# Expert mixing by seven block products per pair of token tiles, in six passes

**Profiler page.** The page is one execution under the profiler, slowest core; times in us unless marked ns, Lnnn a source line. Parts: engine busy times, 40 slices in busy tenths (PEclk is TensorE's granted clock), DMA queues, the critical chain, the costliest instruction groups (busy, mean ns, idle before and its releaser), DMA issues.

```text
span 4454.6 us, 55055 instructions; the slowest of 8 cores (4436.8 to 4454.6 us)
## 1 busy us (share of the span) xinstructions
PE 4350.7 (98%) x20840; PEld 1983.2 (45%) x20840; DVE 1738.8 (39%) x2138; ACT 787.4 (18%) x1289; POOL 325.1 (7%) x346
## 2 busy tenths in 40 slices
PE   6999999999999999999999999999999999899998
PEld 3444444444444444444444444444444444344443
DVE  1100000012222222225655645444444477456654
ACT  2000000024444444412122000000000000122232
POOL 0100000000000000000000000000000000133353
PEclk9999999999999999999999999999999999899999
DMA  8833511143112511166766654142112132233324
GB/s 244 151 76 76 103 49 38 38 86 85 57 57 60 130 40 53 55 153 189 216 173 178 152 120 117 39 95 58 39 40 68 40 105 71 65 124 98 99 93 137
DMA packets 270517, 430.74 MB, mean 97 GB/s; under 512 B 14227, under 2 KB 152852, under 8 KB 263012
## 3 DMA queue, kind: packets, MB, share of 16 engines
q1 hardware_dynamic: 218020, 315.54, 22.4%
q0 software_dynamic: 47760, 90.71, 12.3%
q10 hardware_dynamic: 4480, 20.97, 1.3%
HBM read 383.00 MB, written 118.10 MB: 112 GB/s over the span
## 4 chain that ended last, share of the span: by engine, by line
PE 90%; DVE 3%; DMA 3%; issue 1%; ACT 1%; SPq 1%; DVEq 0%; ACTq 0%; POOLq 0%
PE pE L1347 29%; PE pQU L664 20%; PE pP L524 20%; PE pO L1682 10%; PE pW L987 5%; DMA y_s<-abuf 1%; DVE abuf L1106 1%; DMA ybf_s<-abuf 1%; DMA kst<-wkT 1%; PE pS L1569 1%; PE pS L1593 1%; PE pS L1634 1%; PE pS L1596 1%; PE pAO L1623 1%; PE pKV L539 1%
## 5 line engine op out<-in xcount | busy, mean ns | idle before, releaser
L1347 PE MATMUL pE<-arena,ybf 128*128 128x512 bf16 x4096 | 886.8, 379 | 0.0
L1347 PEld LDWEIGHTS pE<-arena,ybf 128*128 128x128 bf16 x4096 | 400.1, 98 | 479.5
L1682 PE MATMUL pO<-waoT,arena 128*128 128x512 bf16 x2048 | 511.8, 380 | 0.0
L987 PE MATMUL pW<-ou,arena 128*128 128x512 bf16 x2048 | 451.6, 379 | 0.9 <-ACT uf L706 0.9
L1376 DVE TENSOR_TENSOR wstage<-pE,wrt 128x1024 bf16<-128x1024 f32 x192 | 235.0, 1224 | 549.9 <-PE pE L1347 549.6
L609 DVE CAST vtmr<-pP 128x1024 bf16<-128x1024 f32 x64 | 78.4, 1225 | 782.8 <-PE pP L524 782.8
L1798 ACT ACTIVATE pt<-pS 128x512 bf16<-128x512 f32 (+2 forms) x144 | 80.2, 559 | 1405.7 <-PE pS L1599 1354.5
L1384 DVE TENSOR_REDUCE accf<-wstage 128x128 f32<-128x1024 bf16 x168 | 319.1, 1900 | 18.7 <-DVE wstage L1376 1.8
L987 PEld LDWEIGHTS pW<-ou,arena 128*128 128x128 bf16 x2048 | 197.2, 98 | 262.1 <-issue 32.9
L1682 PEld LDWEIGHTS pO<-waoT,arena 128*128 128x128 bf16 x2048 | 198.2, 98 | 234.1 <-issue 8.0
L524 PE MATMUL pP<-ar0a,xb 128*128 128x512 bf16 x1024 | 233.6, 388 | 18.1 <-ACT ar0a L463 18.1
(11 more groups left out here) (200 smaller groups left out, 3794.5 us busy)
## 6 DMA issues: line engine op xcount, KB each, us to landing
ybf<-ybf_s SPq DMA_DIRECT2D x60, 1024.0 KB, 6.5
xb<-xbf_s SPq DMA_DIRECT2D x24, 2048.0 KB, 8.2
xs<-x_fm SPq DMA_DIRECT2D x128, 256.0 KB, 4.8
ys<-y_s SPq DMA_DIRECT2D x128, 256.0 KB, 2.8
z_fm<-a SPq DMA_DIRECT2D x64, 512.0 KB, 3.1
y_s<-abuf SPq DMA_DIRECT2D x56, 512.0 KB, 8.4
xbf_s<-xb SPq DMA_DIRECT2D x8, 2048.0 KB, 8.7
oub_s<-oust SPq DMA_DIRECT2D x64, 256.0 KB, 2.4
```

Of the source, the lines that this page charges most:

```text
L987: mm = e.matmul(pW[:, n % 4, :], arena0[:, j, k * 128:(k + 1) * 128], ou[c % 2][:, j, :], start=(j == 0), stop=(j == NCH - 1))
L1347: mm = e.matmul(pPE[x % 3][:, nn * 512:(nn + 1) * 512], ybf[i % 3][:, j, (g % 2) * 128:(g % 2 + 1) * 128], wpart(pi, hf, j, nn), start=(j ...
L1682: mm = e.matmul(pO2[:, n % 2, :], arena0[:, ei, k * 128:(k + 1) * 128], waoT(c)[:, ei, :], start=(ei == 0), stop=(ei == E - 1))
```

**Old kernel.**

| what | value |
| --- | --- |
| time, median of 3 runs (lowest, highest) | 4770.03 us (4454.36, 5356.97) |
| profiled execution: time | 4456.18 us |
| profiled execution: span of the slowest core | 4454.6 us |
| granted TensorE clock, all cores | 0.991 to 0.992 |
| PE busy | 4350.7 us, 98% |
| VectorE, ScalarE, GpSimd busy | 1738.8, 787.4, 325.1 us |
| the 6144 matmuls of the mixing (L1347) | 886.8 + 226.3 + 222.5 us busy |
| chain that ended last | PE 90%, of it L1347 29% |

**Reference program.**

```
x = layernorm(x + attn(x));  x = layernorm(x + ffn(x))
def ffn(x):                       # 16 experts, head size 128; causal over the sequence
    w = routing weights, one per token and expert
    def mix(proj):                                   # proj: [16, 2048, 128]
        pe = einsum('nc,ech->neh', x, proj)          # all 16 experts for every token
        return einsum('ne,neh->nh', w, pe)
    q, k, v = mix(q_proj), mix(k_proj), mix(v_proj)
    ao = softmax(causal(q k^T / sqrt(128))) v
    return einsum('enh,ehc->nc', einsum('ne,nh->enh', w, ao), o_proj)
```

**Change tried.** A pair of token tiles (256 tokens, A) times one set of eight experts (1024 columns, B) over D = 2048 was eight products of quarters: tokens in two halves, D in two halves, columns in two halves. Now seven such products are computed (each eight matmuls of 128x512), of sums and differences of the quarters of A (`ysum`, four per pair: two by GpSimd, two by VectorE) and of B (`tset` and one quarter of `wset` overwritten, once per pass). The products accumulate in five PSUM banks; ScalarE copies four intermediate results out with the routing weights as scale, one expert of 128 columns at a time, VectorE weights three, and a reduction over 16 (first tile) or 12 (second tile) terms per head column finishes each tile. The first three pairs of pass 0 stay plain. Six passes (q, k, v, each in two sets of eight experts) replace the three; `y` is loaded 96 times instead of 60. The partial sum of every tile is kept in float32 between the two passes of a projection. The columns of the three projections are reordered on the host so that four experts stand side by side for each head column. The centering of `oproj` moves to the K,V stage, is stored in bf16 to HBM and loaded again at the end of the mixing. Buffers of the last stage are placed elsewhere.

```diff
+            def oproj_in(h):
+                if h > 0:
+                    e.wait_ge(s_oc, h)
+                    e.dma_start(opc_s[h - 1], opcb[:]).then_inc(s_opw, 16)
+                if h < E:
+                    e.dma_start(opst[:], oproj_h[:, h, :]
+                                ).then_inc(s_opl, 16)
...
+                if 16 <= G <= 48 and G % 2 == 0:
+                    oproj_in((G - 16) // 2)
                 if G == 33:
...
+            def center(h):
+                e.wait_ge(s_opl, 16 * h + 16)
+                e.reduce_sum(osum[:, h:h + 1], opst[:],
+                             axis=AX.X).then_inc(s_os, 1)
+                e.wait_ge(s_os, 2 * h + 1)
+                e.tensor_scalar(omean[:, h:h + 1], osum[:, h:h + 1],
+                                1.0 / D, None, ALU.mult).then_inc(s_os, 1)
+                e.wait_ge(s_os, 2 * h + 2)
+                if h > 0:
+                    e.wait_ge(s_opw, 16 * h)
+                e.tensor_scalar(opcb[:], opst[:], omean[:, h:h + 1], None,
+                                ALU.subtract).then_inc(s_oc, 1)
...
+                if 17 <= G <= 47 and G % 2 == 1:
+                    center((G - 17) // 2)
...
+        NPL = 3
+        NX = 96
+        NW = NX - NPL
...
+        def y_quarter(x, a, b):
+            return ybf[x % 3][:, 8 * b:8 * b + 8, 128 * a:128 * a + 128]
+        def w_quarter(ps, a, b):
+            return wset[ps % 2][:, 8 * a:8 * a + 8, 512 * b:512 * b + 512]
+        def load_w_part(e, ps, g):
+            src = fmap(pallh[("pallq", "pallk", "pallv")[ps // 2]])
+            c = ps % 2 * 1024
+            e.dma_start(wset[ps % 2][:, 4 * g:4 * g + 4, :],
+                        src[:, 4 * g:4 * g + 4, c:c + 1024]
+                        ).then_inc(s_wl[ps % 2], 16)
+        def wait_w(e, ps):
+            e.wait_ge(s_wl[ps % 2], 64 * (ps // 2 + 1))
+        def sum1(e, w):
+            e.tensor_tensor(ysum[:, 0, :, :], y_quarter(w + NPL, 1, 0),
+                            y_quarter(w + NPL, 1, 1), ALU.add
+                            ).then_inc(s_yp, 1)
+        def sum3(e, w):
+            e.tensor_tensor(ysum[:, 2, :, :], y_quarter(w + NPL, 0, 0),
+                            y_quarter(w + NPL, 1, 0), ALU.subtract
+                            ).then_inc(s_yp, 1)
...
+            for m in range(56):
+                store_yb(m)
+            e.wait_ge(s_wg, 128)
+            for g in range(2):
+                load_w_part(e, 1, g)
+            wait_w(e, 0)
+            t = tset[0]
+            e.tensor_tensor(t[:, 0, :, :], w_quarter(0, 0, 1),
+                            w_quarter(0, 0, 0), ALU.subtract
+                            ).then_inc(s_tp, 1)
+            e.wait_ge(s_tp, 1)
+            e.tensor_tensor(t[:, 1, :, :], w_quarter(0, 1, 1),
+                            t[:, 0, :, :], ALU.subtract).then_inc(s_tp, 1)
+            e.wait_ge(s_tp, 2)
+            e.tensor_tensor(t[:, 2, :, :], w_quarter(0, 1, 0),
+                            t[:, 1, :, :], ALU.subtract).then_inc(s_tp, 1)
+            e.wait_ge(s_yst[2], 192)
+            e.wait_ge(s_ybs[2], 192)
+            wait_y(e, NPL)
+            sum1(e, 0)
+            sum3(e, 0)
+            for g in range(2, 4):
+                load_w_part(e, 1, g)
+            for m in range(56, 64):
+                store_yb(m)
...
+                    plain_mix(e, g // 2)
...
+        def tok_w(g, c):
+            return wrt[:, g, c:c + 4].rearrange(
+                "p (o e) -> p o e", o=1).broadcast_to([128, 128, 4])
+        def by_expert(ps_tile):
+            return ps_tile.rearrange("p (h e) -> p h e", e=4)
+        def plain_mix(e, t):
+            e.wait_ge(s_pe, t + 1)
+            if t > 0:
+                e.wait_ge(s_pr, t)
+            for hf in range(2):
+                e.tensor_tensor(
+                    wstage[:, :, 4 * hf:4 * hf + 4],
+                    by_expert(pPE[t % 3][:, hf * 512:hf * 512 + 512]),
+                    tok_w(t, 4 * hf), ALU.mult).then_inc(s_pm, 1)
+            e.wait_ge(s_pm, 2 * t + 2)
+            e.reduce_sum(
+                acc[:, t, :].rearrange("p (b o) -> p b o", o=1),
+                wstage[:], axis=AX.X).then_inc(s_pr, 1)
...
+            def product(w, k, ps, dst, lhs, rhs, start):
+                for j in range(8):
+                    mm = e.matmul(dst[:], lhs[:, j, :], rhs[:, j, :],
+                                  start=(start and j == 0), stop=(j == 7),
+                                  skip_group_check=True)
+                mm.then_inc(s_p[k], 1)
...
+            for t in range(2, 2 * NPL):
+                plain_tile(e, t)
+            for w in range(NW + 1):
+                x = w + NPL
+                ps, v = x // 16, w - 1
+                pv = (x - 1) // 16
+                if w < NW:
+                    wait_y(e, x)
+                    if w == 0:
+                        e.wait_ge(s_mm1, 16)
+                        e.wait_ge(s_s2, 8)
+                    if w >= 2:
+                        e.wait_ge(s_xm, w - 1)
+                    product(w, 1, ps, pXX[w % 2], y_quarter(x, 0, 0),
+                            w_quarter(ps, 0, 0), True)
+                if w > 0:
+                    e.wait_ge(s_sb, w)
+                    e.wait_ge(s_yp, 2 * w)
+                    product(v, 7, pv, pXX[v % 2], ysum[:, 2, :, :],
+                            w_quarter(pv, 0, 1), False)
+                if w in trans_at:
+                    transposes(trans_at[w])
+                if w < NW:
+                    if w == 0 or x % 16 == 0:
+                        e.wait_ge(s_tp, 3)
+                        e.wait_ge(s_td, 4 + 16 * ps)
+                    if w >= 2:
+                        e.wait_ge(s_ym, w - 1)
+                    elif w == 0:
+                        e.wait_ge(s_pm, 4 * NPL)
+                    e.wait_ge(s_yp, 2 * w + 1)
+                    product(w, 5, ps, pYY[w % 2], ysum[:, 0, :, :],
+                            tset[ps % 2][:, 0, :, :], True)
+                    e.wait_ge(s_sa, w + 1)
+                    e.wait_ge(s_yv, 2 * w + 1)
+                    product(w, 6, ps, pXX[w % 2], ysum[:, 1, :, :],
+                            tset[ps % 2][:, 1, :, :], False)
+                if w > 0:
+                    e.wait_ge(s_sd, w)
+                    product(v, 4, pv, pXX[v % 2], y_quarter(x - 1, 1, 1),
+                            tset[pv % 2][:, 2, :, :], False)
+                if w < NW:
+                    if w > 0:
+                        e.wait_ge(s_zm, w)
+                    product(w, 2, ps, pZ, y_quarter(x, 0, 1),
+                            w_quarter(ps, 1, 0), True)
+                    e.wait_ge(s_sf, w + 1)
+                    e.wait_ge(s_yv, 2 * w + 2)
+                    product(w, 3, ps, pYY[w % 2], ysum[:, 3, :, :],
+                            w_quarter(ps, 1, 1), False)
...
+        def ac_mix(e):
+            def copies(src, dst, s0, g, c, done):
+                for i in range(4):
+                    op = e.activation(dst[:, :, s0 + i],
+                                      by_expert(src[:])[:, :, i], AF.Copy,
+                                      scale=wrt[:, g, c + i:c + i + 1])
+                op.then_inc(done, 1)
+            e.wait_ge(s_ln, 128)
+            for w in range(NW + 1):
+                x = w + NPL
+                c, g = x // 16 % 2 * 8, 2 * (x % 16)
+                cv, gv = (x - 1) // 16 % 2 * 8, 2 * ((x - 1) % 16)
+                v = w - 1
+                if w < NW:
+                    e.wait_ge(s_p[1], w + 1)
+                    if w >= 2:
+                        e.wait_ge(s_r1, w - 1)
+                    copies(pXX[w % 2], wst1[:, w % 2], 8, g, c, s_sa)
+                if w > 0:
+                    e.wait_ge(s_p[7], w)
+                    copies(pXX[v % 2], wst2[:, v % 2], 4, gv + 1, cv + 4,
+                           s_sd)
+                if w < NW:
+                    e.wait_ge(s_p[5], w + 1)
+                    if w >= 2:
+                        e.wait_ge(s_r2, w - 1)
+                    copies(pYY[w % 2], wst2[:, w % 2], 8, g + 1, c + 4, s_sf)
+                    e.wait_ge(s_p[6], w + 1)
+                    copies(pXX[w % 2], wst1[:, w % 2], 12, g, c + 4, s_sb)
+        def po_mix(e):
+            for w in range(NW):
+                x = w + NPL
+                ps = x // 16
+                if w > 0:
+                    e.wait_ge(s_p[7], w)
+                    sum3(e, w)
+                if w + 1 < NW:
+                    e.wait_ge(s_p[5], w + 1)
+                    e.wait_ge(s_yv, 2 * w + 1)
+                    wait_y(e, x + 1)
+                    sum1(e, w + 1)
+                if 1 <= ps <= 4 and 1 <= x % 16 <= 4:
+                    if x % 16 == 1:
+                        e.wait_ge(s_p[4], 16 * ps - NPL)
+                    load_w_part(e, ps + 1, x % 16 - 1)
         def ve_mix(e):
-            for x in range(4, len(items)):
-                mix(e, x)
+            def weigh(src, dst, g, c, done):
```

(170 more changed lines are left out.)

317 lines of the change are left out of this document (121 added, 196 removed).

**Effect.** New time over old: 0.9681, so faster.

| what | before | after |
| --- | --- | --- |
| time, median (lowest, highest), 4 runs each | 4626.39 us (4454.36, 5356.97) | 4770.82 us (4323.20, 5064.73) |
| ratio of the runs with an undisturbed clock, 95% interval | | 0.9681, 0.9605 to 0.9757 |
| 6144 and 5400 matmuls of the mixing, core 6 before, core 0 after: from the end of the stage ahead to the last product | 1347.5 us | 1226.9 us |
| span of these cores | 4454.6 us | 4331.5 us |

The kernel became 3.2% faster. The medians do not compare the kernels: three of the four runs of the changed kernel had a lower granted TensorE clock on one die or both (0.83 to 0.93) and took 4618.6 to 5064.7 us, and two of the four of the old one took 4770.0 and 5357.0, so only runs and cores without it are compared.

The account below looks back on a forecast made before the run. TensorE was taken to bound the mixing, with the other engines fitting in the 12.1 us of a pair. The sum was 4456.2 - 161 + 18 + 12 = 4325 us, range 4290 to 4400.

Parts of the forecast that it names:

- the first term of the sum: Whole kernel: the 4456.2 us of the kernel before, from which the forecast subtracted and added its other terms.
- 161 us removed on the path: Mixing on TensorE: 5400 matmuls instead of 6144, the 744 removed at 216.5 ns each saving 161 us.
- ScalarE 4.4 us a pair of tiles: Mixing, beside TensorE: 16 copies at 0.28 us, 4.4 us of the 12.1 us of a pair.
- GpSimd 4.8 us a pair: Mixing, beside TensorE: two sums of 1024 elements at twice the 1.19 us of 512, 4.8 us a pair.
- VectorE 8.8 us a pair, 11.2 in the second half of a pass: Mixing, beside TensorE: weightings, reductions, sums and small additions take 8.8 us; up to two weight sums make it 11.2.
- the way to a slower kernel that the prediction named: Mixing on VectorE: slow reductions 6.65 us, strided weightings 4.1, 14.7 us a pair, kernel near 4555 us; slower 0.06.
- It fits, barely: Mixing: VectorE's 8.8 us, 11.2 in second halves of passes, fits in the 12.1 us of a TensorE pair.
- 18 us in the opening: Start of mixing: TensorE idle 18 us, as the first fifth product waits for VectorE's six plain tiles and four weight sums.
- 12 us of waits at the passes: Mixing, at passes: VectorE's work barely fits a pair, so some waits show, some 12 us.
- The centering in the K,V stage is free: K,V stage: the centering moved there costs nothing, as VectorE has room.

**Why the prediction was right in its sum and wrong in its range and some terms.**

The main cause of the outcome is the smaller number of matmuls. The mixing runs 5400 of 128x512 instead of 6144 on an engine that had no idle time, and at 215.8 ns each the 744 removed are 161 us. With one product put back in every pair of tiles and all else as changed, the kernel took 4475.5 to 4480.1 us, 0.55% more than before the change (4449.8 to 4457.1 us) and some 153 us more than the changed kernel (4321.2 to 4331.0 us, all at a clock of 0.988 or more). So the seven products are the whole gain, and everything else that the change brought costs about 24 us.

The step that failed is the first term of the sum. The forecast of 4325 us, 4290 to 4400, started from the 4456.2 us of one execution with a clock of 0.991 to 0.992 on all cores and put the cost of a lower clock at nothing, without a reason, although the three times of before ran from 4454 to 5357 us. Of the first four runs of the changed kernel one had a clock of 0.988 to 0.990 on all cores and took 4323.20 us. The others had 0.83 to 0.93 on one die or both and took 4618.6, 4923.0 and 5064.7 us, and the median, 4770.82 us, lies 371 us above the range. In the profiled one cores 0 to 3 took 4312 to 4332 us at 0.988 to 0.989, cores 4 to 7 4580 to 4617 us at 0.920 to 0.926, with the same program. Why the clock is lower in some executions stays open. Of the sum of the changes the total came near: 4325/4456.2 = 0.971 was forecast, measured 0.968 (0.9605 to 0.9757) at the higher clock.

Point by point:

- *161 us removed on the path.* Right, as the kernel with eight products shows.
- *ScalarE 4.4 us a pair of tiles.* Mis-sized: its busy time is 9.2 us. The copies of 128 columns were taken at the 0.28 us of a contiguous one; with every fourth column read and every sixteenth or twelfth written they took 1.03 to 1.09 us each and, overlapping, start every 0.57 us. It stayed hidden in 12.1 us.
- *GpSimd 4.8 us a pair.* Measured 2.33 + 2.18 = 4.5 us.
- *VectorE 8.8 us a pair, 11.2 in the second half of a pass, where it also forms sums of weights.* The reductions came out as forecast (2.29 + 1.75 us against 4.0), so the way to a slower kernel that the prediction named, a reduction at the old 1.9 us for 1024 elements, did not happen; nor did the strided weightings slow down (0.68 us). For that way the prediction reckoned 14.7 us a pair and 4555 us; with sums of weights in only five of the six passes, as the kernel has them, its own terms give 14.5 us and some 4540. The sums were not 1.2 us each but 0.68 us alone and 1.9 to 2.6 us while GpSimd worked on its own. In the second halves the total still came out, 11.2 us, by luck, as short and long sums even out. The additions of the float32 partial sums, set at 0.3 us, took 0.76 to 0.96 us each, two in every pair of the odd passes, whose first halves have 10.1 to 10.5 us a pair and not 8.8. With GpSimd's sums cut to an eighth VectorE's second sum took 0.70 us, and the kernel was not faster. The Trainium skill, SBUF — State Buffer, in "SBUF: two separate sides", says of the pair of ports that VectorE and GpSimd share that it "is an **exclusive lock**, not a bandwidth split", held for the whole instruction; for two-source VectorE operations against GpSimd ones that read SBUF the traces here agree, 0.68 against up to 2.61 us for the same sum.
- *It fits, barely.* It fits: at seven products TensorE is the slowest. With 49 matmuls in a pair instead of 56 the kernel gained only 63 to 81 us of the 140 us removed. Most pairs then took 11.1 us instead of 10.6, with a wait of 0.3 us for ScalarE's copies, though ScalarE was busy for only 9.2 of them. TensorE waited 22.6 us more for VectorE's weightings, nearly all at the fourth and sixth pair of a pass, where a weight load holds up a load of `y`, and with it the sums of GpSimd and VectorE. So ScalarE's copies, in their order between the products, and these loads stood next in line, and not VectorE's work in the second halves.
- *18 us in the opening.* The term of the sum that was furthest off: the wait named was there, but not the other. Against the same work before, the opening lost 27.4 us: 73.9 us to the end of the six plain tiles where the old kernel took 58.1, and 16.8 us for the first 24 matmuls of the products instead of 5.2. In the latter is the predicted wait for VectorE's weight sums, 8.6 us. Not foreseen were 12.1 us more of waiting for the first load of `y` (15.9 against 3.8 us): GpSimd issues two weight loads at the same moment, and `y` lands after 18.1 us, where the old kernel's loads of the same stretch took 9.5. Moved behind GpSimd's weight sums, these loads cost TensorE's start nothing (wait 4.4 us), but the kernel took 4318.5 to 4323.6 us as before: the 8.7 us won up to the first second product were lost behind it again, all but 1.6, since the loads then met the next loads of `y`. Put into the second and third pair they did so a third time, 4322.1 to 4322.9 us.
- *12 us of waits at the passes.* The size was near, the place wrong. The 92 pairs behind the first second product took 1126.6 us on core 0 where 92 x 12.085 are 1111.8, 14.8 us more. Of these 4.3 are at the second pair (2.4 us of wait for `y` and the slow matmuls behind it), 3.5 are waits for VectorE at the fourth and sixth pairs of passes, and 3.5 are sixteen groups of transposes of q and k, which the old mixing has too; most of the rest is 0.02 to 0.03 us in every pair. Another 2.8 us, for ScalarE, stand before the last product.
- *The centering in the K,V stage is free.* The profiles agree: on cores 0 to 3 the stage ahead of the mixing ended at 2422.0 to 2430.7 us before and at 2418.6 to 2435.3 after. It was not tried by itself.

The sum of the changes thus held with errors that partly cancel. On the two cores compared it is 161 - 27.4 - 14.8 - 2.8 us, and 3.5 us of a shorter last stage (669.3 against 672.8 us) and 4.9 us that the old mixing had lost behind its first six tiles, less 0.9 us by which the stage ahead ended later: 123 us, as their spans differ by 123.1. The executions at the higher clock differ by 133 us (4456.2 and 4323.2), as the core taken here was the slowest of its die, by 7 to 19 us.

**What to carry to other kernels.**

Where a stage is bound by TensorE without a gap, taking out one product in eight pays nearly in full (153 of 161 us here), but only down to the engine that comes next: count each other engine's work per pair in the new access patterns, and measure how far one could go by cutting a product short. Bulk loads of weights need a place of their own: beside a short stream with a buffer's worth of slack, two to four 1 MB loads cost some 7 to 9 us in each of the three places where they were put. A wait taken away on the path is a gain only if what was waited for does not come back at the next buffer. And before a time is forecast, look at how far the runs of the kernel before lie apart: here that was more than the whole gain.

**What the runs showed of the hardware.**

- The same two-byte sum on VectorE, 1024 elements a partition, took 0.68 us alone and 1.9 to 2.6 us while GpSimd worked on SBUF. The Trainium skill, VectorE: DVE Perf Modes, in "What auto-detection actually checks", has two-byte tensors in unit steps at twice the rate; the trace agrees, with 0.68 us against 1.22 us for four-byte elements of that number in the first layer norm.
- ScalarE's copies with strided source and destination took 1033 to 1087 ns for 128 columns and start every 0.57 us in a row, against 276 ns for a contiguous exponential of 128 columns. Which of the two strides costs it was not tried, nor what the scale, one per partition here and fixed there, adds.
- VectorE's reduction of 1024 two-byte elements over eight terms took 1900 ns with the terms 128 elements apart, in the old mixing, and 1220 ns with them side by side, in the plain tiles of the changed kernel.
- After 8.6 us of idle TensorE came back at half its clock. The windows of core 0 (us, then busy us and count of PE, PEld, DVE, ACT, POOL, then the granted clock, 0.50 being 1.2 GHz):

```profile
2519.50:2523.00 3.50, 3.49 (x9) 1.27 (x10) 0.25 (x1) 0.00 (x0) 0.00 (x0) 0.50 1.11 268
2523.00:2526.00 3.00, 3.00 (x11) 1.07 (x10) 0.00 (x0) 2.51 (x4) 0.00 (x0) 0.63 1.12 218
2526.00:2529.40 3.40, 3.38 (x16) 1.35 (x14) 0.00 (x0) 2.43 (x4) 0.00 (x0) 1.00 1.11 254
```

So such a wait costs more than its length: eight matmuls took 3.57 us behind it instead of 1.89.
